# An attention block and a mixture of experts on one core: constants and divisions of the first block moved off SBUF-only operands, LN3 sums set between the last shared takes, ranks set behind one down product

## The chip, the cores and the metric

One core of a Trainium2 chip runs the whole program. The metric is device time in microseconds (us) of one execution; the median of three runs is given. The engines are named as the profile names them: PE is TensorE (PEld its weight loads), DVE is VectorE, ACT is ScalarE, POOL is GpSimd, SP is SyncE, which issues DMAs here.

## The reference

8192 tokens (16 sequences of 512) of 256 values pass through two layers in fp32. Cut to what matters:

```
x = x + attn_block(LN(x))          # attn_block has its own LN, residuals, MLP
  q, k, v = LN'(.) @ wq, wk, wv + b; fq, fk = elu(q)+1, elu(k)+1
  per token: kv[d,e] = sum_h fk[h,d] v[h,e];  k_sum[d] = sum_h fk[h,d]
  attn[h,e] = sum_d fq[h,d] kv[d,e] / (sum_d fq[h,d] k_sum[d] + 1e-6)
  y = q_x + attn @ wo + bo;  y + proj(gelu(fc(LN(y))))
x = x + moe(LN(x))                  # LN3
  2 of 8 experts by gate logits; softmax of the two; silu(g)*u, down
  plus a shared expert: (silu(x@sg_gate) * (x@sg_up)) @ sg_down
```

The sum over heads is inside one token, so a token's attention is a 16 by 16 table of head products: elementwise work of 4096 values per token, which PE cannot do as a matmul.

## The kernel before

The tokens are cut into 16 blocks of 512 (four tiles of 128 tokens each). A software pipeline runs over periods c = 0 to 18: in period c the attention core works on block c, stage b (out projection, LN2, MLP) on block c-1, stage c (gate logits, ranks, shared expert's up product) on block c-2, stage d (shared expert's down product and store) on block c-3. `body(c, j)` exists once for every engine and writes the order of that engine's work by hand; semaphores tie the engines together. `stages(c)` gives `core` (c < 16), `more` (c < 15), `stage_b`, `stage_c`, `stage_d`. After the periods an expert phase of 71 tiles of 256 sorted rows follows; its tables (`tables()`) are made by DVE once the last block's rows have been ranked.

Attention in a steady period: DVE does two of the four tiles and ten of the sixteen heads of a third, POOL the rest. For a tile, a product of 4096 values per token, a sum over 16, a second product and a second sum run one after the other. Period 0 has an order of its own, `first_block()`, on DVE, POOL and PE: DVE does tiles u = 1 and u = 3 (`own_part`), POOL makes the products of two others (`scores`, `mixed`, each one instruction of 4096 values per partition), and PE adds them up with identity matmuls (`pool_sums`, L1578), after which ACT copies the sums back to SBUF (`take_sums`). `den_first` holds the four denominators in PSUM, `inv_first` their reciprocals in SBUF; `divide` multiplies a tile by its reciprocals and writes `attn`. The last `divide` of the first block raises `attn_ready`, on which PE starts period 1 with the transposes of `attn` (L1470).

`constants()` on DVE writes the first free row of each expert (`free_row`, a copy of 8 values, L1337) and the rows of zeros that fill spare space; it stands behind `features(0, 0)`, which gives POOL its first product to make.

In stage c, ACT empties six banks of the shared expert's up product (`take_shared`, L762, alternating Silu and Copy) while PE fills them (L1631). LN3 of a block is `ln3_scales` on ACT: per half block two sums (L784), the mean (L787), two sums of squares (L790), then Ln, Exp and two small products (L793, L797, L800). In period 15 (`core and not more`) both halves stand behind the last take and behind a load of ACT's table for Exp and Ln; the next thing in ACT's order is `take_pair` of period 16 (L753), which PE's out projection (L1484 with `wo_sb`) waits for.

In period 17 (stage c without stage b) PE makes the gate logits (L1616), two tiles of the shared down product (`down`, L1484 with `sgdn_sb`), then `ranks` (L1649, L1651), then the other two tiles. DVE picks the experts from the logits (`choose`, its last instruction L1174 makes `chosen`) and places the rows from the ranks (`place`, `weights`, `tables`, `pad_at` L1353). SP then issues eight copies of spare rows, the first experts' weights and the first two tiles of sorted rows, on which the expert phase starts (transposes L1675, products L1688).

## Time and profile before

| what | value |
|---|---|
| median of 3 runs | 1758.97 us (1758.11 to 1759.81) |
| the profiled execution's own time | 1756.6 us |
| its span, from first to last instruction | 1754.7 us |
| busy share of the span | PE 96%, PEld 70%, DVE 67%, POOL 66%, ACT 52% |
| chain of work that ended last, by engine | PE 87%, ACT 5%, DVE 4%, issue 2%, DMA 1%, SP queue 1% |
| mean granted clock of PE | 0.983 of full speed |

The profiled execution was 2.4 us faster than the median of the runs. Times in rows are from the start of its span. The granted clock is 1.00 at PE's level of 2.4 GHz and 0.50 at its level of 1.2 GHz. The periods end near 1155 us, and the expert phase fills the rest.

### The profile page before, as it was taken

The numbers are of one execution on the slowest core, as the hardware profiler recorded it, in microseconds if no ns is written. First come the engines' busy times: TensorE is split into PE (matmuls) and PEld (weight loads), VectorE is DVE, ScalarE is ACT, GpSimd is POOL, SyncE is SP. The second block draws the span as 40 slices with busy tenths as digits, with TensorE's granted clock in tenths as the row PEclk, the third lists the DMA queues.
The fourth block names the chain that finished last, engine by engine and source line by source line (L and its number), as shares of the span: only waits on it lengthen the run. The fifth ranks groups of instructions, "written<-read, shape, count | busy, mean of one in ns | idle before, by whom it ended". The sixth has DMA issues, their size and how long they took to land.

```text
span 1754.7 us, 25629 instructions
## 1 busy us (share of the span) xinstructions
PE 1682.2 (96%) x7243; PEld 1230.4 (70%) x7289; DVE 1176.5 (67%) x1967; ACT 903.8 (52%) x2240; POOL 1166.0 (66%) x624
## 2 busy tenths in 40 slices
PE   5888999999999999999999997989999999999997
PEld 3655665665665665665665664668888888888886
DVE  7999999999999999999999992222222222222221
ACT  4266667667667667667667636522232232232232
POOL 4779889889899899899889891314333333333333
PEclk9998999999999999999999998999999999999999
DMA  4211111111111111111111111166776766767774
GB/s 150 75 51 63 49 51 47 50 57 40 48 53 43 48 47 49 48 50 47 48 42 55 37 48 37 55 199 154 160 167 153 161 165 153 162 164 154 165 161 78
DMA packets 89455, 157.20 MB, mean 90 GB/s; under 512 B 8896, under 2 KB 72128, under 8 KB 89024
## 3 DMA queue, kind: packets, MB, share of 16 engines
q1 hardware_dynamic: 60512, 112.58, 20.6%
q0 software_dynamic: 28896, 44.06, 14.7%
q8 instruction: 21, 0.34, 0.1%
q14 instruction: 26, 0.21, 0.0%
HBM read 101.79 MB, written 48.56 MB: 86 GB/s over the span
## 4 chain that ended last, share of the span: by engine, by line
PE 87%; ACT 5%; DVE 4%; issue 2%; DMA 1%; SPq 1%; POOL 0%; POOLq 0%; ACTq 0%; DVEq 0%
PE p_b L1484 18%; PE p_b L1538 13%; PE p_b L1688 10%; PE p_b L1699 10%; PE p_b L1631 9%; PE p_q L1688 7%; PE p_q L1456 6%; PE p_v L1688 4%; PE p_v L1456 3%; PE p_b L1470 2%; PE p_xT L1675 2%; ACT rows L706 1%; ACT xmid L706 1%; PE p_xT L1616 1%; DVE prod L1014 1%
## 5 line engine op out<-in xcount | busy, mean ns | idle before, releaser
L654 POOL DMA_INDIRECT out_rows<-prod_pool,prod x142 | 221.2, 1558 | 385.8 <-ACT prod_pool L937 355.4
L523 POOL TENSOR_TENSOR prod_pool<-prod_pool 128x2048 f32<-128x2048 f32 (+1 forms) x180 | 347.6, 1931 | 15.1 <-DVE attn L1064 1.1
L1538 PE MATMUL p_b<-bT,fc_sb 128*128 128x512 f32 x512 | 231.1, 605 | 1.3 <-ACT bT L858 1.3
L1484 PE MATMUL p_b<-proj_sb,hid 128*128 128x256 f32 x1024 | 230.5, 379 | 0.0
L1484 PEld LDWEIGHTS p_b<-proj_sb,hid 128*128 128x128 f32 x1024 | 189.7, 190 | 29.4 <-issue 0.5
L1688 PE MATMUL p_b<-prod,exp_up 128*128 128x256 f32 x840 | 187.1, 379 | 0.0
L1014 DVE TENSOR_TENSOR prod<-p_q,eqk 128x4096 f32<-128x4096 f32 (+1 forms) x47 | 184.0, 3914 | 4.6
L1051 DVE TENSOR_REDUCE qkv<-prod 128x256 f32<-128x4096 f32 (+1 forms) x47 | 183.7, 3910 | 1.6
L1038 DVE TENSOR_TENSOR prod<-p_q,v_dve 128x2048 f32<-128x2048 f32 (+2 forms) x60 | 177.4, 2956 | 1.6
L1023 DVE TENSOR_REDUCE p_q<-prod 128x128 f32<-128x2048 f32 (+2 forms) x60 | 177.4, 2957 | 1.1
L574 POOL DMA_INDIRECT rows_sorted<-rows,slot x128 | 125.3, 979 | 79.0 <-issue 34.5
L1538 PEld LDWEIGHTS p_b<-bT,fc_sb 128*128 128x128 f32 x512 | 97.7, 194 | 113.5 <-issue 106.2
L1631 PE MATMUL p_b<-x3T,sgup_sb 128*128 128x512 f32 x384 | 171.8, 592 | 0.0
L1688 PEld LDWEIGHTS p_b<-prod,exp_up 128*128 128x128 f32 x840 | 156.9, 190 | 19.9
L1418 DVE TENSOR_TENSOR prod_pool<-prod,p_b 128x256 f32<-128x256 f32 x105 | 44.3, 422 | 179.7 <-ACT prod L929 179.7
L537 POOL TENSOR_TENSOR prod_pool<-fqk_pool 128x4096 f32<-128x4096 f32 x16 | 120.8, 7553 | 39.6 <-DVE fqk_pool L995 39.5
L937 ACT ACTIVATE prod_pool<-p_b,prod 128x256 f32<-128x256 f32 x142 | 59.5, 470 | 160.5 <-PE p_b L1699 160.5
L1688 PE MATMUL p_q<-prod,exp_up 128*128 128x256 f32 x576 | 132.5, 384 | 0.8 <-ACT prod L923 0.8
L863 ACT ACTIVATE hid<-p_b,fcb_sb 128x512 f32<-128x512 f32 x128 | 87.9, 687 | 82.8 <-PE p_b L1538 82.8
L1456 PE MATMUL p_q<-wqkv_sb,xnT 128*128 128x512 f32 x256 | 122.6, 601 | 5.7 <-DVE prod L1038 3.1
L544 POOL TENSOR_TENSOR prod_pool<-s_pool,v_pool 128x4096 f32<-128x4096 f32 x16 | 126.2, 7886 | 0.1
L1631 PEld LDWEIGHTS p_b<-x3T,sgup_sb 128*128 128x128 f32 x384 | 69.8, 190 | 75.1 <-issue 71.5
(207 smaller groups left out, 3005.3 us busy)
## 6 DMA issues: line engine op xcount, KB each, us to landing
exp_up<-in_experts SPq DMA_DIRECT2D x71, 768.0 KB, 4.6
prod<-rows_sorted SPq DMA_DIRECT2D x71, 260.0 KB, 2.8
xin<-in_x SPq DMA_DIRECT2D x16, 512.0 KB, 3.4
xres<-in_x SPq DMA_DIRECT2D x16, 512.0 KB, 3.8
xres<-xmid POOLq DMA_DIRECT2D x16, 512.0 KB, 4.6
out_rows<-x SPq DMA_DIRECT2D x16, 512.0 KB, 2.9
exp_dn<-in_experts SPq DMA_DIRECT2D x8, 384.0 KB, 5.5
out_rows<-prod_pool,prod POOLq DMA_INDIRECT x142, 3.8
```

The costliest lines, as they stand in the source:

```text
L523: done(g.tensor_tensor(prod_pool[:, at:at + n * w], prod_pool[:, at:at + n * w], prod_pool[:, at + n * w:at + 2 * n * w], ALU.add))
L654: pool.indirect_dma_start(out=out[:, :], out_offset=bass.IndirectOffsetOnAxis(ap=tok_i[j][:, a:a + 1], axis=0), in_=yg[j][:, a * D:(a + 1) ...
L1014: return v.tensor_tensor(at[:, 0:n * HH].rearrange("p (h g d) -> p h g d", h=n, g=HEADS), p_qk[u % 2][:, 0:n * HD].rearrange("p (h d) -> p ...
L1023: done.later(v.tensor_reduce(p_qk[u % 2][:, lo * HEADS:hi * HEADS], prod[:, lo * HH:hi * HH].rearrange("p (a d) -> p a d", d=HD), AX.X, AL ...
L1038: ins = v.tensor_tensor(prod[:, lo * HH:hi * HH].rearrange("p (h e g) -> p h e g", h=n, e=HD), p_qk[u % 2][:, lo * HEADS:hi * HEADS].rearr ...
L1051: done.later(v.tensor_reduce(qkv[u % 2][:, 0:n].rearrange("p h e -> p (h e)"), prod[:, 0:n * HH].rearrange("p (a g) -> p a g", g=HEADS), A ...
L1456: t_.matmul(bnk[:, 0:hi - lo], xnT[u % 2][:, k, :], wqkv_sb[:, k, lo:hi], start=k == 0, stop=False)
L1484: ins = t_.matmul(o, src[:, k, t * P:(t + 1) * P], w[:, k, :], start=k == 0, stop=bias_at is None and k == chunks - 1)
L1538: ins = t_.matmul(bnk[:], fc_sb[:, k, f * P:(f + 1) * P], bT[:, k, :], start=k == 0, stop=k == KC - 1)
L1631: ins = t_.matmul(bnk[:], sgup_sb[:, k, lo:lo + P], x3T[:, k, :], start=k == 0, stop=k == KC - 1)
L1688: ins = t_.matmul(gu_banks[j][i][:, part * TILE:(part + 1) * TILE], exp_up[j][:, at:at + P], xgT[j][:, c * TILE:(c + 1) * TILE], start=c = ...
L1699: ins = t_.matmul(y_bank[:, h * D:(h + 1) * D], hgT[j][:, i * TILE + h * P:i * TILE + (h + 1) * P], exp_w(e, at, at + D), start=i == 0, st ...
```

## The change

There are four edits. On DVE `constants()` moves in front of `features(0, 0)`. In the first block, the reciprocals of tiles 0 and 2 are taken in place in PSUM (`inverse` on `den_first`), and their divisions read them there; `inv_first` keeps only the two that go with tiles whose sums lie in PSUM. On ACT `ln3_scales` is split into `ln3_sums` and `ln3_finish`, and in period 15 the two sums stand between the takes, the first behind take 1 and the second behind take 3. On PE `ranks` of period 17 stands behind one tile of the down product, with three tiles after it.

```diff
-        inv_first = sb("inv_first", [P, 4 * HEADS])
+        inv_first = sb("inv_first", [P, 2 * HEADS])
...
-            def ln3_scales(c, j, k):
+            def ln3_halves(c, k):
                 tiles = range(TPB // 2 * k, TPB // 2 * (k + 1))
-                half, n = slice(tiles[0], tiles[-1] + 1), 2 * (c - 1) + k + 1
+                return tiles, slice(tiles[0], tiles[-1] + 1), 2 * (c - 1) + k + 1
+
+            def ln3_sums(c, j, k):
+                tiles, half, n = ln3_halves(c, k)
                 wait(act, x1_read, n)
...
+            def ln3_finish(c, k):
+                tiles, half, n = ln3_halves(c, k)
                 act.wait_ge(ln3_var, TPB // 2 * n)
...
                 if stage_b and (more or not core):
-                    ln3_scales(c, j, 0)
-                    ln3_scales(c, j, 1)
+                    for k in range(2):
+                        ln3_sums(c, j, k)
+                        ln3_finish(c, k)
...
+                    if core and not more:
+                        ln3_sums(c, j, 0)
                     take_shared(c, range(2, 4))
+                    if core and not more:
+                        ln3_sums(c, j, 1)
...
                     take_shared(c, range(4, 2 * HCH))
                 if core and not more:
                     table_exp_ln()
-                    ln3_scales(c, j, 0)
-                    ln3_scales(c, j, 1)
+                    ln3_finish(c, 0)
+                    ln3_finish(c, 1)
...
-                def inverses(lo, hi):
-                    done(v.reciprocal(inv_first[:, lo * HEADS:hi * HEADS], den_first[:, lo * HEADS:hi * HEADS]))
...
                 sums_2(1)
-                inverses(0, 1)
+                inverse(den_first[:, 0:HEADS])
                 features(0, 3)
                 done.sync()
-                done(divide(0, 0, qkv[1][:], inv_first[:, 0:HEADS]))
+                done(divide(0, 0, qkv[1][:], den_first[:, 0:HEADS]))
...
                 sums_2(3)
+                inverse(den_first[:, HEADS:2 * HEADS])
                 done.sync()
-                inverses(1, 4)
-                done.later(divide(2, 0, qkv[1][:], inv_first[:, HEADS:2 * HEADS]))
+                done(v.reciprocal(inv_first[:], den_first[:, 2 * HEADS:]))
+                done.later(divide(2, 0, qkv[1][:], den_first[:, HEADS:2 * HEADS]))
                 for n, t, src in ((3, POOL_TILE, p_b3), (4, 1, p_b2)):
                     wait(dve, first_pool, n)
                     ins = divide(t, 0, src[:, 0:D].rearrange("p (h e) -> p h e", e=HD),
-                                 inv_first[:, (n - 1) * HEADS:n * HEADS])
+                                 inv_first[:, (n - 3) * HEADS:(n - 2) * HEADS])
...
             split_bias()
+            constants()
             features(0, 0)
             dve.wait_ge(feat_ready, 1)
             dve.sem_inc(pq_free, 1)
-            constants()
...
                 if stage_d:
-                    down(c, range(TPB - 1 if stage_b else TPB // 2 if stage_c else TPB))
+                    down(c, range(TPB - 1 if stage_b else 1 if stage_c else TPB))
                 if stage_c and not stage_b:
                     ranks(c)
-                    down(c, range(TPB // 2, TPB))
+                    down(c, range(1, TPB))
```

DVE's order at the start of the program, before (a row is the line, the operation, output and inputs, the output's shape and the semaphores waited for; `sg_g` holds the bias that is split, `fqk_pool` is what POOL reads):

```order
L1329 CAST bias_bf<-sg_g 32x512 [waits dve_done]
L990 SCALAR_TENSOR_TENSOR fqk_pool<-eqk,p_q 128x256 [waits qkv_taken,bias_ready]
L995 SCALAR_TENSOR_TENSOR fqk_pool<-eqk,p_q 128x16x16
L1337 COPY free_row<-iota_r 128x8 [waits feat_ready]
L1338 MEMSET rows 128x520 [waits dve_done]
L1339 TENSOR_SCALAR rows<-iota_p 128x1 [waits dve_done]
L1340 TENSOR_SCALAR rows<-iota_p 128x1 [waits dve_done]
L990 SCALAR_TENSOR_TENSOR eqk<-eqk,p_q 128x256 [waits qkv_taken]
```

And in the changed kernel:

```order
L1339 CAST bias_bf<-sg_g 32x512 [waits dve_done]
L1347 COPY free_row<-iota_r 128x8 [waits bias_ready]
L1348 MEMSET rows 128x520 [waits dve_done]
L1349 TENSOR_SCALAR rows<-iota_p 128x1 [waits dve_done]
L1350 TENSOR_SCALAR rows<-iota_p 128x1 [waits dve_done]
L1002 SCALAR_TENSOR_TENSOR fqk_pool<-eqk,p_q 128x256 [waits qkv_taken]
L1007 SCALAR_TENSOR_TENSOR fqk_pool<-eqk,p_q 128x16x16
L1002 SCALAR_TENSOR_TENSOR eqk<-eqk,p_q 128x256 [waits feat_ready,qkv_taken]
```

The four instructions of `constants()` now stand between the last cast of the bias and the first feature of tile 0, ahead of the wait for ACT's first take; lines of the changed kernel are about ten higher.

ACT's order at the end of period 15, before, from the third take of the shared product on (`sg_g`, `sg_u` are the takes, `act_junk` the sums' discarded output):

```order
L762 ACTIVATE sg_g<-p_b 128x512 [waits up_psum,down_psum]
L762 ACTIVATE sg_u<-p_b 128x512 [waits up_psum]
L762 ACTIVATE sg_g<-p_b 128x512 [waits up_psum,down_psum]
L762 ACTIVATE sg_u<-p_b 128x512 [waits up_psum]
L776 ACT_TABLE_LOAD
L784 ACTIVATE act_junk,sum_c<-x_0 128x256 [waits x1_read]
L784 ACTIVATE act_junk,sum_c<-x_0 128x256
L787 ACTIVATE mean_c<-sum_c 128x2 [waits ln3_sum]
L790 ACTIVATE act_junk,square_c<-x_0,mean_c 128x256 [waits ln3_mean]
L790 ACTIVATE act_junk,square_c<-x_0,mean_c 128x256
L793 ACTIVATE sq_c<-square_c,eps 128x2 [waits ln3_var]
L797 ACTIVATE rs_c<-sq_c 128x2 [waits rows_ready,ln3_log]
```

And in the changed kernel, from the same third take on:

```order
L762 ACTIVATE sg_g<-p_b 128x512 [waits up_psum,down_psum]
L762 ACTIVATE sg_u<-p_b 128x512 [waits up_psum]
L787 ACTIVATE act_junk,sum_c<-x_0 128x256 [waits x1_read]
L787 ACTIVATE act_junk,sum_c<-x_0 128x256
L790 ACTIVATE mean_c<-sum_c 128x2 [waits ln3_sum]
L793 ACTIVATE act_junk,square_c<-x_0,mean_c 128x256 [waits ln3_mean]
L793 ACTIVATE act_junk,square_c<-x_0,mean_c 128x256
L762 ACTIVATE sg_g<-p_b 128x512 [waits up_psum,down_psum]
L762 ACTIVATE sg_u<-p_b 128x512 [waits up_psum]
L776 ACT_TABLE_LOAD
L800 ACTIVATE sq_c<-square_c,eps 128x2 [waits ln3_var]
L804 ACTIVATE rs_c<-sq_c 128x2 [waits rows_ready,ln3_log]
```

The sums of the first half stand ahead of these rows, those of the second stand between the fourth and the fifth take, and behind the table load only Ln, Exp and the small products are left. The number of table loads is unchanged.

PE's order in period 17, before, from the last logits on:

```order
L1616 MATMUL p_xT<-gate_sb,x3T 128x8 x7
L1484 MATMUL p_b<-sgdn_sb,sg_g 128x256 [waits shared_h]
L1484 MATMUL p_b<-sgdn_sb,sg_g 128x256 x5
L1651 MATMUL p_xT<-chosen,before_bf 128x8 [waits chosen_ready]
L1649 MATMUL p_xT<-chosen,ones_bf 128x8
```

And in the changed kernel:

```order
L1626 MATMUL p_xT<-gate_sb,x3T 128x8 x7
L1494 MATMUL p_b<-sgdn_sb,sg_g 128x256 [waits shared_h]
L1494 MATMUL p_b<-sgdn_sb,sg_g 128x256 x2
L1661 MATMUL p_xT<-chosen,before_bf 128x8 [waits chosen_ready]
L1659 MATMUL p_xT<-chosen,ones_bf 128x8
```

Three matmul calls of the down product, instead of six, now stand between the logits and the first matmul of the ranks; each call is two matmuls in the trace.

## Rows read from the trace of the kernel before

**Rows 1.** Chain of waits, 15 to 95 us: start us, us, engine, tile, line

```profile
19.86 7.53 DVE free_row L1337
...
70.80 3.36 DVE attn L1064 x3
```

**Rows 2.** Timeline, 0 to 75 us: start, duration, engine, line, operation, idle before

```profile
18.80 0.42 DVE L990 SCALAR_TENSOR_TENSOR fqk_pool<-eqk,p_q 128x256 f32<-128x256 f32 x1 [2.69 <-ACT v_pool L690]
...
19.80 7.54 POOL L537 TENSOR_TENSOR prod_pool<-fqk_pool 128x4096 f32<-128x4096 f32 x1 [16.34 <-DVE fqk_pool L995]
...
19.86 7.51 DVE L1337 COPY free_row<-iota_r 128x8 f32<-128x8 f32 x1
...
22.60 0.38 ACT L700 ACTIVATE sg_u<-p_v 128x256 f32<-128x256 f32 x1
...
28.33 0.41 DVE L990 SCALAR_TENSOR_TENSOR eqk<-eqk,p_q 128x256 f32<-128x256 f32 x1
...
28.42 0.39 ACT L697 ACTIVATE exp_dn<-p_v 128x256 f32<-128x256 f32 x1
...
33.58 0.42 DVE L1092 SCALAR_TENSOR_TENSOR exp_dn<-eqk,p_q 128x256 f32<-128x256 f32 x1
```

**Rows 3.** Timeline, the sums on PE, and the first block's end

```profile
27.40 7.17 PE L1578 MATMUL p_b<-prod_pool,ident 128*128 128x256 f32 x32 [0.28 <-POOL prod_pool L537]
...
42.25 10.07 PE L1578 MATMUL p_b<-exp_dn,ident 128*128 128x256 f32 x32 [4.78 <-POOL exp_dn L537]
...
65.65 7.56 POOL L537 TENSOR_TENSOR prod_pool<-fqk_pool 128x4096 f32<-128x4096 f32 x1 [5.21 <-DVE fqk_pool L995]
...
70.80 2.69 DVE L1064 TENSOR_TENSOR attn<-qkv,inv_first 128x256 f32<-128x256 f32 x1
...
74.21 1.09 PE L1470 MATMUL p_b<-ident,attn 128*128 128x128 f32 x8 [0.37 <-DVE attn L1064]
```

**Rows 4.** Instructions of line 1064: duration ns min/median/max, first and last start us

```profile
L1064 DVE TENSOR_TENSOR attn<-qkv,p_q x45: 320/415/422, 98.3 to 1058.2; 128x256 f32<-128x256 f32 x30, 128x160 f32<-128x160 f32 x15
```

**Rows 5.** Windows: us, busy time (count) of each engine, granted clock, DMA

```profile
42.00:52.00 10.00, 9.75 (x32) 8.12 (x33) 9.83 (x8) 0.09 (x1) 7.76 (x2) 0.69 0.01 2
...
1152.00:1160.00 8.00, 4.47 (x12) 3.50 (x13) 0.37 (x2) 0.60 (x1) 0.00 (x0) 0.63 0.74 258
```

**Rows 6.** Timeline, the end of period 15

```profile
1049.72 0.60 ACT L762 ACTIVATE sg_u<-p_b 128x512 f32<-128x512 f32 x1 [1.06 <-PE p_b L1631]
...
1057.20 1.28 ACT L776 ACT_TABLE_LOAD   x1
...
1064.03 0.29 ACT L793 ACTIVATE sq_c<-square_c,eps 128x2 f32<-128x2 f32 x1
...
1064.98 1.06 ACT L753 ACTIVATE bT<-p_b 128x512 f32<-128x512 f32 x2
...
1065.70 2.05 PE L1484 MATMUL p_b<-wo_sb,bT 128*128 128x256 f32 x4 [5.91 <-ACT bT L753]
```

**Rows 7.** Timeline, period 17 and the start of the expert phase

```profile
1126.04 4.54 PE L1484 MATMUL p_b<-sgdn_sb,sg_g 128*128 128x256 f32 x12 [0.23 <-POOL sg_g L583]
...
1127.90 0.22 DVE L1174 TENSOR_REDUCE chosen<-onehot 128x32 bf16<-128x64 f32 x1
...
1130.42 0.17 PE L1651 MATMUL p_xT<-chosen,before_bf 128*128 128x8 bf16 x1
...
1145.33 5.45 PE L1484 MATMUL p_b<-sgdn_sb,sg_g 128*128 128x256 f32 x24 [1.41 <-DVE sg_g L1385]
...
1154.69 1.09 PE L1675 MATMUL p_xT<-ident,prod 128*128 128x128 f32 x4 [3.92 <-DMA prod<-rows_sorted]
...
1156.62 5.80 PE L1688 MATMUL p_q<-prod,exp_up 128*128 128x256 f32 x16 [0.84 <-ACT prod L923]
```

**Rows 8.** Chain of waits, whole span: shared down, first and last of twelve periods

```profile
283.99 3.99 PE p_b L1484 x18
...
1008.76 3.99 PE p_b L1484 x18
```

## The prediction

> **What bounds the kernel now.** I read the chain of waits first. Its share by engine, in the table above, is 87% PE, so most of the span moves only if PE gets less to do, and this change takes no matmul away. What is left are the stretches in which the chain leaves PE, and I asked for the chain of those stretches. In the first 75 us it runs through DVE, and two of its pieces are strange: a copy of 8 values that takes 7.53 us, and three divisions of 256 values that take 3.36 us [rows 1]. The timeline of all engines beside them explains both. The copy starts 0.06 us after POOL's first product of 7.54 us and ends with it [rows 2]. The first of the three divisions, 2.69 us, starts inside a product of POOL that ends at 73.21 us, and ends 0.28 us after that [rows 3]. Yet 45 divisions of the same shape or smaller that read their divisor from PSUM never took over 0.422 us, in periods in which POOL is busy most of the time [rows 4]. So it is an instruction with both ends, or both inputs, in SBUF that POOL's product holds up. The other two stretches are at 1057 to 1066 us, where PE waits 5.91 us for ACT's `bT` [rows 6], and at 1126 to 1157 us, where the chain goes from the ranks through DVE's tables and SP's DMAs to the expert phase, for whose first rows PE waits 3.92 us [rows 7].
>
> **The change, part by part.** Constants. Between tile 0's features and tile 1's first feature at 28.33 us DVE spends 8.5 us, of which the copy takes 7.51 [rows 2]; the other three instructions fill the 0.96 us from 27.37 to 28.33. In their new place, POOL has nothing to multiply, and DVE waits 2.69 us for ACT ahead of 18.80 us [rows 2]. The four need 0.96 us and one copy of 8 values, which I bound by the 0.41 us of an instruction of 256 values: under 1.4 us, so they are hidden, with 1.3 us of cover to spare.
>
> What is late next? Tile 1's features can start when ACT's copy `sg_u` ends, at 22.98 us. From their start to the feature of tile 2 at 33.58 us DVE needs 5.25 us [rows 2], which would give 28.3 us. But that feature also needs ACT's copy that ends at 28.81 us [rows 2], and ACT's row doesn't hang on DVE. So it starts at 28.85 us: 4.7 us are won of the 8.5, and the rest turns into waits for ACT.
>
> First block, DVE. From there the same instructions follow one on the other. The first division no longer touches `inv_first`, which saves about 0.2 us with the wait that it had ahead, so DVE reaches POOL's product for block 1, at 65.65 us before [rows 3], 4.9 us earlier: at 60.7 us, to end near 68.3 us. The final division stood at 70.80 us; it moves to 66.1 us, as one reciprocal becomes two (0.2 us more, my estimate from a second start of about 0.25 us). It would again fall inside POOL's product. With its divisor in PSUM it costs 0.42 us, the highest of [rows 4], in place of 2.69, which saves 2.27. Sum for `attn_ready`: 4.9 - 0.2 + 2.3 = 7.0 us.
>
> First block, PE. PE must be as early too. It was ready for the transposes 0.37 us ahead of DVE [rows 3], at 73.84 us, so a gain on DVE alone would be worth 0.4 us. What PE waits for on the way is POOL's second product, 4.78 us ahead of 42.25 us [rows 3]; that product starts 4.7 us earlier, as it stands behind tile 2's feature, and the wait is gone. Behind that wait 32 matmuls took 10.07 us at a granted clock of 0.69 over the window, and the same 32 took 7.17 us earlier on, without such a wait [rows 3, 5]: the engine had idled and fell from 2.4 to 1.2 GHz. Without the wait I take 7.17. PE is then ready 4.7 + 2.9 = 7.6 us earlier, at 66.2 us, and DVE's 67.2 decides. At the slow rate PE would be ready 4.7 us earlier. I take 7.0, with 4.7 as the lower end.
>
> From here both engines of period 1 are early by the same amount. Each block costs 65.9 us (724.8 us for eleven periods, [rows 8]), and each wait in them is for an engine that is early as well, so the lead should reach period 15 whole.
>
> LN3 of period 15. From the table load at 1057.20 to `bT` at 1064.98 us ACT needs 7.78 us: the load with its gap 1.30, two finishes of 0.95 (1064.03 to 1064.98) and two rounds of sums of 2.29 [rows 6]. The sums move ahead. ACT's takes of 0.60 us come 1.06 to 1.18 us apart, because it waits for PE (one row of it in [rows 6], four such waits behind take 1), 4.5 us in all for 4.58 us of sums. The first sums go behind the take that ends at 1050.32 us and end at 1052.6; two takes, already due, end at 1053.8; the second sums end at 1056.1, and the last two takes at 1057.3, 0.1 us later than now. Their input needs no new wait, since `x1_read`, which they wait for, already holds PE's third and fourth up products. PE's last up products need the banks of takes 0 and 1 only, so nothing is queued behind the late ones, and POOL's product of the takes has until PE's shared down. Then 1.30 + 1.90 us bring `bT` to 1060.5: 4.5 us earlier. PE's transposes of `attn` end at 1059.8, so ACT remains the last. PE's wait shrinks from 5.91 to 1.4 us. The matmuls behind it ran at half rate for a while (the first four in 2.05 us, [rows 6]); whether they run faster or stay slow longer is open, 1.5 us either way, and I take none of it.
>
> Ranks of period 17. Two tiles of the down product took 4.54 us from 1126.04; one takes 2.27 and ends at 1128.31 us. `chosen` is there at 1128.12, so the ranks start 2.1 us earlier than 1130.42 [rows 7]. DVE's tables, SP's issues and POOL's scatters hang on them and move along. PE does the third tile after the ranks, and its total until 1150.78 us (1145.33 + 5.45) is unchanged. The first rows of the expert phase would come at 1152.6 us instead of 1154.69, so PE is free in time: 2.1 us. Its wait falls from 3.92 to 1.8 us. Behind the longer wait the granted clock is 0.63, and 16 matmuls took 5.80 us [rows 5, 7]. At the rate of the first-block sums (10.07 for 7.17 even with only part of them slow) they would take at most 4.1 us, and at a full doubling 2.9; so up to 2.9 us could come back, and I take half, 1.4, since 1.8 us lies between no wait and the one that lost the clock. By the Trainium skill (TensorE: Matmul & The Clock Gate, Part 1: The HAM clock gate) which matmuls of a kernel come out slow varies from run to run, so that this refund, and that of the first sums, could fail in one run and come in another; the sum by that would lie between 11.3 and 16.4 us. No row here can show it, since one execution was traced.
>
> Sum: 7.0 + 4.5 + 2.1 + 1.4 = 15.0 us. The profiled execution took 1756.6 us, so 1741.6 for one like it. Its runs have a median 2.4 us higher, 1758.97, and I put the same 15.0 below that: **1744.0 us**.
>
> **The rivals.** *PE decides the first block.* If the clock falls there all the same, PE is ready at 69.1 us and the part gives 4.7: 12.7 us, 1746.3. The profile speaks against it, as the idle time ahead of the fall is gone. Chance 0.12. *The lead of the first block is lost in periods 1 to 3*, because a DMA or POOL keeps its own time there: 8.0 us remain, 1751.0. POOL starts on block 1 only 4.9 us earlier [rows 3], but it waits later for DVE. Chance 0.06. *The sums don't fit between the takes*, because ACT is late for them, and the chain still ends 4.5 us later: 10.5 us, 1748.5. The waits of 1.06 us speak against it; 0.05. *The other side: the phase between engines.* In the loop's blocks DVE and POOL share their way into SBUF, as the copy shows. If a lead of DVE over POOL let some instruction fall inside POOL's products in every period, each of the thirteen blocks 2 to 14 would pay. At 1.15 us a block the whole gain is gone, and above 1.4 the kernel is slower; at 1.5 it would take 1763.5. Against it: the divisions that read PSUM are never held up [rows 4], and the periods repeat within a few tenths. Chance 0.07, of which 0.03 slower.
>
> **How the numbers follow.** The forecast has 0.70. Its own range is 1739.5 to 1748.5: the clock's open terms (1.4 for the refund, 1.5 for the out projection, 2.3 for the first sums) don't come together. The range of 1738.5 to 1751 reaches down to all refunds at once and up to the second rival, and leaves out the fourth and some of the scatter between runs (1758.11 to 1759.81). About 0.2%, 3.5 us, can be told from no change. The first four cases are faster by more, 0.93; the phase gives 0.04 the same and 0.03 slower.
>
> **What would show it.** Right: the copy of 8 values at 16 to 18 us in under 0.4 us; no division over 0.6 us in the first block; POOL's second product at 30 us; PE's second sum without a wait and in about 7.2 us; the first transposes of `attn` at 67 us, and the shared down products of the periods 7 us earlier than [rows 8] throughout. Period 15: `bT` some 3.2 us behind the last take's end. Period 17: ranks 2.1 to 2.3 us behind the start of the down product, and PE's wait for the first sorted rows below 2 us. Wrong: a new wait of PE for ACT's takes near the end of period 15, periods longer than 65.9 us, or transposes of `attn` at 69 us behind slow matmuls.

## The result, and the profile after

The changed kernel takes 1744.84 us (median of 4 runs, 1744.11 to 1746.28), the kernel before 1758.54 us on the same chip (4 runs, 1757.98 to 1759.81). The ratio is 0.9922, with a 95% interval from 0.9905 to 0.9939: 13.7 us less, where 15.0 had been forecast. The profiled execution has a span of 1742.7 us, 12.0 us less than before, at a mean granted clock of 0.985.

The page of the changed kernel: busy time by engine, and the chain that ended last, by engine.

```profile
span 1742.7 us, 25628 instructions
...
PE 1680.7 (96%) x7243; PEld 1227.5 (70%) x7289; DVE 1166.9 (67%) x1968; ACT 904.1 (52%) x2240; POOL 1166.9 (67%) x624
...
PE 89%; ACT 5%; DVE 2%; issue 2%; DMA 1%; POOL 1%; SPq 1%; POOLq 0%; ACTq 0%; DVEq 0%
```

DVE's share of the chain is halved; PE's is up because the rest has shrunk. The timeline of the first block in the changed kernel (it answers to [rows 2, 3]):

```profile
16.11 0.17 DVE L1347 COPY free_row<-iota_r 128x8 f32<-128x8 f32 x1
...
17.95 0.42 DVE L1002 SCALAR_TENSOR_TENSOR fqk_pool<-eqk,p_q 128x256 f32<-128x256 f32 x1 [0.62 <-ACT v_pool L690]
...
18.95 7.54 POOL L537 TENSOR_TENSOR prod_pool<-fqk_pool 128x4096 f32<-128x4096 f32 x1 [15.48 <-DVE fqk_pool L1007]
...
22.24 0.42 DVE L1002 SCALAR_TENSOR_TENSOR eqk<-eqk,p_q 128x256 f32<-128x256 f32 x1 [3.37 <-ACT sg_u L700]
...
28.15 0.42 DVE L1101 SCALAR_TENSOR_TENSOR exp_dn<-eqk,p_q 128x256 f32<-128x256 f32 x1 [0.70 <-ACT exp_dn L697]
...
36.84 7.17 PE L1588 MATMUL p_b<-exp_dn,ident 128*128 128x256 f32 x32 [0.21 <-POOL exp_dn L537]
...
59.92 7.56 POOL L537 TENSOR_TENSOR prod_pool<-fqk_pool 128x4096 f32<-128x4096 f32 x1 [7.79 <-DVE fqk_pool L1007]
...
65.15 0.42 DVE L1076 TENSOR_TENSOR attn<-qkv,p_b 128x256 f32<-128x256 f32 x1
...
66.29 1.09 PE L1480 MATMUL p_b<-ident,attn 128*128 128x128 f32 x8 [0.75 <-DVE attn L1076]
```

Read it against the old rows. The copy of 8 values takes 0.17 us, not 7.51, and DVE still has 0.62 us of waiting left behind the constants, where the forecast gave 1.3 to spare (in a second trace of this kernel, `after_again` below, none is left). What is late next is ACT, named by the two waits of 3.37 and 0.70 us, as forecast. PE's second sum starts 0.21 us after the work ahead of it, not 4.78, and takes 7.17 us, not 10.07. The division at 65.15 lies inside POOL's product and takes 0.42 us, not 2.69. The transposes of `attn` start at 66.29 us instead of 74.21: 7.9 us, of which 0.85 is an earlier start of tile 0 in this execution (17.95 for 18.80 us; it lay between 17.2 and 18.8 in all the traces).

Does the lead last? The chain of the changed kernel, the shared down product of the first and the last of the twelve periods (as [rows 8]):

```profile
275.78 3.99 PE p_b L1494 x18
...
1000.68 3.99 PE p_b L1494 x18
```

They stand 8.2 and 8.1 us earlier, and the eleven periods between take 724.9 us for 724.8. Nothing is lost on the way. The end of period 15 in the changed kernel (as [rows 6]):

```profile
1042.14 0.41 ACT L787 ACTIVATE act_junk<-x 128x256 bf16<-128x256 f32 x1
...
1044.31 0.57 ACT L762 ACTIVATE sg_g<-p_b 128x512 f32<-128x512 f32 x1
...
1048.52 0.60 ACT L762 ACTIVATE sg_u<-p_b 128x512 f32<-128x512 f32 x1 [0.20 <-PE p_b L1641]
...
1049.13 1.28 ACT L776 ACT_TABLE_LOAD   x1
...
1052.31 1.06 ACT L753 ACTIVATE bT<-p_b 128x512 f32<-128x512 f32 x2
...
1053.03 1.10 PE L1494 MATMUL p_b<-wo_sb,bT 128*128 128x256 f32 x4 [0.97 <-ACT bT L753]
```

The sums fill the gaps between takes, the last take ends at 1049.12, and `bT` begins 3.19 us behind it (3.2 forecast). PE waits 0.97 us for it instead of 5.91. Period 17 and the start of the expert phase (as [rows 7]):

```profile
1114.16 1.98 PE L1494 MATMUL p_b<-sgdn_sb,sg_g 128*128 128x256 f32 x6 [0.24 <-POOL sg_g L583]
...
1116.29 0.19 PE L1661 MATMUL p_xT<-chosen,before_bf 128*128 128x8 bf16 x1
...
1119.79 13.20 SPq L473 DMA_DIRECT2D rows_sorted<-rows_sorted  x8
...
1133.46 5.45 PE L1494 MATMUL p_b<-sgdn_sb,sg_g 128*128 128x256 f32 x24 [1.42 <-DVE sg_g L1395]
...
1142.53 1.09 PE L1685 MATMUL p_xT<-ident,prod 128*128 128x128 f32 x4 [3.63 <-DMA prod<-rows_sorted]
```

The ranks come 2.13 us after the down product's start, for 4.38 before. But PE's wait for the first sorted rows is 3.63 us, hardly less than 3.92, and the transposes behind it still take 1.09 us. SP's eight issues of spare rows took 13.20 us here; in the trace of before they took 10.91. So in this one execution the gain of the ranks was spent on SP's queue, and whether the edit or chance did that was the first thing to find out.

### The profile page after: what moved, and what is told of

Its sections match the earlier page's. It is cut to its first block, busy times and chain, and to the rows that moved or that the text cites. A ratio compares the mean times of both kernels' runs of the same rounds, so it can differ in the third digit from the quotient of the medians.

```text
span 1742.7 us, 25628 instructions
## 1 busy us (share of the span) xinstructions
PE 1680.7 (96%) x7243; PEld 1227.5 (70%) x7289; DVE 1166.9 (67%) x1968; ACT 904.1 (52%) x2240; POOL 1166.9 (67%) x624
## 4 chain that ended last, share of the span: by engine, by line
PE 89%; ACT 5%; DVE 2%; issue 2%; DMA 1%; POOL 1%; SPq 1%; POOLq 0%; ACTq 0%; DVEq 0%
PE p_b L1494 17%; PE p_b L1548 13%; PE p_b L1698 10%; PE p_b L1709 10%; PE p_b L1641 8%; PE p_q L1698 7%; PE p_q L1466 6%; PE p_v L1698 4%; PE p_v L1466 3%; PE p_b L1480 2%; PE p_xT L1685 2%; PE p_xT L1626 2%; ACT rows L706 1%; ACT xmid L706 1%; PE p_b L1588 1%
## 5 line engine op out<-in xcount | busy, mean ns | idle before, releaser
L523 POOL TENSOR_TENSOR prod_pool<-prod_pool 128x2048 f32<-128x2048 f32 (+1 forms) x180 | 347.9, 1933 | 14.1
```

Of the source, the lines that this page charges most:

```text
L523: done(g.tensor_tensor(prod_pool[:, at:at + n * w], prod_pool[:, at:at + n * w], prod_pool[:, at + n * w:at + 2 * n * w], ALU.add))
```

## The experiments

Times are medians; the ratio is to the kernel before on the same chips. "Gain" is one minus the ratio, times 1758 us.

| kernel | us | ratio (95%) | gain us |
|---|---|---|---|
| `const_only` | 1753.65 | 0.9973 (0.9962 to 0.9984) | 4.7 |
| `div_only` | 1758.03 | 0.9998 (0.9989 to 1.0007) | 0.4 |
| `first_block` | 1751.44 | 0.9960 (0.9946 to 0.9973) | 7.0 |
| `ln3_only` | 1755.32 | 0.9978 (0.9969 to 0.9987) | 3.9 |
| `ranks_only` | 1755.84 | 0.9993 (0.9984 to 1.0001) | 1.2 |
| `no_ranks` | 1746.66 | 0.9945 (0.9933 to 0.9957) | 9.7 |
| `ln3_half` | 1753.51 | 0.9982 (0.9973 to 0.9991) | 3.2 |
| `after_again` | 1741.97 | 0.9919 (0.9906 to 0.9932) | 14.2 |
| `pads_split` | 1739.91 | 0.9893 (0.9878 to 0.9908) | 18.8 |
| `copy_early` | 1746.44 | 0.9932 (0.9918 to 0.9945) | 12.0 |

### The first block: one edit, the other, both

`const_only` is the kernel before with one edit:

```diff
+            constants()
             features(0, 0)
             dve.wait_ge(feat_ready, 1)
             dve.sem_inc(pq_free, 1)
-            constants()
```

> Constants ahead of tile 0's features, divisions as before. If POOL's products hold up divisions whose two inputs lie in SBUF, the last division of the first block still waits: it would start near 66 us, inside POOL's product that ends near 68 us, so that attn_ready comes near 69.3 us and the gain is 4.7 us (3.9 to 5.5). PE's second sum should follow POOL's product without a wait and take about 7.2 us, at a full clock. If the copy alone was the loss and the place of the divisor doesn't matter, the gain is that of the whole first block, 7 us or more, and the last division takes about 0.42 us.

`div_only` is the kernel before with the other:

```diff
-                inverses(0, 1)
+                inverse(den_first[:, 0:HEADS])
...
-                done(divide(0, 0, qkv[1][:], inv_first[:, 0:HEADS]))
+                done(divide(0, 0, qkv[1][:], den_first[:, 0:HEADS]))
...
+                inverse(den_first[:, HEADS:2 * HEADS])
...
-                inverses(1, 4)
-                done.later(divide(2, 0, qkv[1][:], inv_first[:, HEADS:2 * HEADS]))
+                done(v.reciprocal(inv_first[:], den_first[:, 2 * HEADS:]))
+                done.later(divide(2, 0, qkv[1][:], den_first[:, HEADS:2 * HEADS]))
```

> Divisions of tiles 0 and 2 read their divisor from PSUM, constants as before. DVE would be 2.3 us earlier at its last division, but PE is ready for the transposes only 0.4 us ahead of DVE's old time, because its second sum starts after the same wait and runs at half the clock. Expected: no more than 0.4 us, within the noise, and PE no longer waits for DVE at the first transposes. The rival, that DVE alone sets the end of the first block, gives 2.3 us.

`first_block` has both of these diffs and no other.

> Constants and divisions together, nothing else: 7.0 us by the prediction's sum, 8.1 by the shared down products of the changed kernel's trace, which were that much earlier (0.9 of it there already at tile 0's features, which would be an accident of that run). The sum of the two runs of one part each would be about 5 us; that it is more says that DVE and PE have to be early together.

To compare traces without the varying start, I take the distance from tile 0's first feature to the shared down product one period ahead of the first in [rows 8] (at 209.92 us in the changed kernel). It is 198.7 us on average in the four traces without an edit of the first block (197.9 to 199.7), 195.5 in `const_only`, 198.1 in `div_only`, and 191.8 on average in the five with both (191.4 to 192.1; whole, that is, so without `copy_early`). The two edits give 3.2 and 0.6 us alone and 6.9 together, and the 0.6 is no more than the scatter of the traces without an edit, so that `div_only` alone isn't told from no gain.

The timeline of `const_only` shows why one alone falls short:

```profile
60.44 7.55 POOL L537 TENSOR_TENSOR prod_pool<-fqk_pool 128x4096 f32<-128x4096 f32 x1 [8.11 <-DVE fqk_pool L995]
...
65.59 2.68 DVE L1064 TENSOR_TENSOR attn<-qkv,inv_first 128x256 f32<-128x256 f32 x1
...
68.99 1.97 PE L1470 MATMUL p_b<-ident,attn 128*128 128x128 f32 x8 [3.27 <-DVE attn L1064]
```

The division is early and is still held until POOL's product ends at 67.99 us. PE, early by more than DVE because its second sum has already lost the wait for POOL, waits 3.27 us, and its transposes then take 1.97 us where they took 1.09. And the timeline of `div_only`:

```profile
40.67 9.43 PE L1576 MATMUL p_b<-exp_dn,ident 128*128 128x256 f32 x32 [4.77 <-POOL exp_dn L537]
...
69.00 0.42 DVE L1064 TENSOR_TENSOR attn<-qkv,p_b 128x256 f32<-128x256 f32 x1
...
71.45 1.04 PE L1468 MATMUL p_b<-ident,attn 128*128 128x128 f32 x8
```

Here the division costs 0.42 us and DVE is done near 70.1 us, but PE gets to the transposes only at 71.45, from its own work and with no wait: its 4.77 us behind POOL and its slow sum are still there. So the two edits are not alike. Moving the constants shortens both chains, DVE's by less than PE's, and is worth 3.2 us alone. The divisions shorten DVE's chain only, which is worth next to nothing as long as PE's chain ends as late, and 3.7 us (6.9 less 3.2) once the constants have moved.

### What POOL holds up

`copy_early` is the changed kernel with the three other instructions of `constants()` put back behind `features(0, 0)`, where POOL's product runs. Only the copy stays early.

```diff
-            constants()
+            done(v.tensor_copy(free_row[:], iota_r[:]))
             features(0, 0)
             dve.wait_ge(feat_ready, 1)
             dve.sem_inc(pq_free, 1)
+            constants()
```

(`constants()` no longer has the copy.)

> The changed kernel, with only the copy of free_row kept ahead of the first features; the memset and the two tensor_scalars of the constants are back behind them, where POOL's product runs. Theory, that what is held there is an instruction that reads and writes SBUF (as the copy's 7.51 us in the kernel before) and not one without an input: the memset and the two small instructions take under 0.7 us in all, or one of the two small ones alone is held, and the loss against the changed kernel is 0 to 1 us with none held. Rival, that any VectorE instruction with its output in SBUF is held: the first of the three takes up to 7.5 us, the second features start that much later, and about the 4.7 us that moving the constants gave alone are lost (1749 to 1750 us).

The timeline of `copy_early`:

```profile
18.46 7.55 POOL L537 TENSOR_TENSOR prod_pool<-fqk_pool 128x4096 f32<-128x4096 f32 x1 [14.99 <-DVE fqk_pool L1007]
...
18.66 0.49 DVE L1347 MEMSET rows<- 128x520 f32 x1 [0.28 <-DVE fqk_pool L1007]
...
19.18 0.15 DVE L1348 TENSOR_SCALAR rows<-iota_p 128x1 f32<-128x1 f32 x1
...
19.37 0.15 DVE L1349 TENSOR_SCALAR rows<-iota_p 128x1 f32<-128x1 f32 x1
...
21.66 0.42 DVE L1002 SCALAR_TENSOR_TENSOR eqk<-eqk,p_q 128x256 f32<-128x256 f32 x1 [2.14 <-ACT sg_u L700]
```

None of the three is held: 0.49, 0.15 and 0.15 us inside a product of 7.55. The rival falls, and so does a part of my own wording: the two small instructions also read and write SBUF, and they run freely. The first shared down product is 191.4 us behind the first feature, as in the changed kernel. So in the whole move of `constants()` only the copy of 8 values mattered. The median is 1.6 us above the changed kernel's 1744.84, whose interval of ratios it overlaps; in its trace the loss stands at the other end, where PE waits 5.60 us for sorted rows behind SP issues of 14.80 us.

By the Trainium skill (SBUF — State Buffer, section Who interferes with whom) GpSimd uses VectorE's second pair of SBUF ports, and an instruction of VectorE needs that pair if it runs in a mode that takes both ports for one tensor, or if it has two inputs in SBUF while the instruction of GpSimd reads SBUF, as POOL's products do here; whoever comes second is blocked for the whole of the other's instruction, and a reduction never needs the pair. By the Trainium skill (VectorE: DVE Perf Modes, section Mode 2×_2P) a copy or tensor_scalar takes that mode if source and result lie in SBUF and their outermost dimension of more than one value is even in both, or odd and equal in both. The traces agree: held are the copy of 8 values (7.51 us) and the division with both inputs in SBUF (2.68); not held are the tensor_scalars of one value per partition (0.15), the memset (0.49), the reduction from SBUF to SBUF (4.42 us, in the changed kernel at 60.13 us, inside a product of POOL) and the divisions with one input in PSUM (0.42).

### LN3: both halves, or one

`ln3_only` is the kernel before with the ACT edit of the change alone:

```diff
                     take_shared(c, range(2))
...
+                    if core and not more:
+                        ln3_sums(c, j, 0)
                     take_shared(c, range(2, 4))
+                    if core and not more:
+                        ln3_sums(c, j, 1)
...
                     table_exp_ln()
-                    ln3_scales(c, j, 0)
-                    ln3_scales(c, j, 1)
+                    ln3_finish(c, 0)
+                    ln3_finish(c, 1)
```

> LN3's sums of period 15 between the takes, nothing else. If ACT's tail was the last wait there: bT 4.5 us earlier against the last take, gain 4.5 us, plus or minus 1.5 us for PE's clock behind the shorter wait. If PE's transposes of attn or the clock set the end instead, less than 3 us.

`ln3_half` is `ln3_only` with the second half's sums taken out from between the takes again:

```diff
                     take_shared(c, range(2, 4))
-                    if core and not more:
-                        ln3_sums(c, j, 1)
...
                     ln3_finish(c, 0)
+                    ln3_sums(c, j, 1)
                     ln3_finish(c, 1)
```

> Only the first half's sums of LN3 stand between the takes in period 15; the second half's stay behind the table load, nothing else is changed. If ACT's tail is what counts, half of the gain: 2.3 us, and bT 5.5 us behind the last take's end instead of 7.8 or 3.2. If a threshold decides (PE's clock keeps its rate only when the wait is short enough), the gain is nearly all or nearly none.

From the start of the up product to `bT` it is 18.9 us without the edit, 16.6 with half of it and 14.3 with the whole: 2.3 us for each half, the 2.29 us of [rows 6]. In `ln3_half`, `bT` begins 5.5 us behind the last take's end, as expected. To the start of the MLP's first matmuls it is 36.6 to 36.9 us without the edit, 34.0 with half of it and 32.5 with the whole (33.2 in `no_ranks`), so that 3.3 to 4.4 us are still there; by the timed runs it is 3.9 (2.3 to 5.5). The half edit's 3.2 us by the timed runs (1.6 to 4.7) can't be told from 2.3 nor from the whole, so the half rests on the traces. Its rows show what came behind `bT`. Timelines of the out projection and the shared down product of period 16, first in `ln3_half`:

```profile
1060.43 2.04 PE L1495 MATMUL p_b<-wo_sb,bT 128*128 128x256 f32 x4 [3.64 <-ACT bT L753]
...
1067.03 1.04 PE L1481 MATMUL p_b<-ident,rows 128*128 128x128 f32 x8
...
1071.00 4.13 PE L1495 MATMUL p_b<-sgdn_sb,sg_g 128*128 128x256 f32 x18
```

and in the changed kernel:

```profile
1057.00 1.04 PE L1480 MATMUL p_b<-ident,rows 128*128 128x128 f32 x8
...
1061.37 7.09 PE L1494 MATMUL p_b<-sgdn_sb,sg_g 128*128 128x256 f32 x18
```

In `ln3_half`, as in the kernel before, the out projection comes out slow (6.60 us from 1060.43 to 1067.03) and the down product after it quick. With the whole edit the projection runs at full speed (3.97 us from 1053.03) and the down product slow. The two together take 10.7 us in `ln3_half`, 11.1 in the changed kernel and 11.3 in the kernel before (5.46 and 5.82), and 10.7 to 11.8 in all twelve traces: the slow stretch mostly changes its place. That is the open term of the out projection of which I took nothing.

### Ranks: alone, left out, and the whole change again

`ranks_only` is the kernel before with:

```diff
-                    down(c, range(TPB - 1 if stage_b else TPB // 2 if stage_c else TPB))
+                    down(c, range(TPB - 1 if stage_b else 1 if stage_c else TPB))
                 if stage_c and not stage_b:
                     ranks(c)
-                    down(c, range(TPB // 2, TPB))
+                    down(c, range(1, TPB))
```

> Ranks behind one tile of the down product, nothing else. By the prediction 2.1 us, and up to 3.5 with the clock's refund. In the trace of the changed kernel the ranks came 2.2 us earlier against the down product, and SP's eight copies of spare rows then took 13.2 us to issue instead of 10.9, so that nothing was left at the expert phase. If that belongs to the change (SP meets other traffic when it starts earlier), the gain here is 0 to 0.5 us and the eight issues take 13 us again. If it was an accident of that execution, they take 10.9 us and the gain is 2 to 3.5 us.

`no_ranks` is the changed kernel with this diff undone.

> The changed kernel with the ranks back behind two tiles of the down product. If the ranks give nothing: the changed kernel's time, 1744.8 us, a gain of 13.7. If they give 2 to 3.5 us: 1747 to 1748.5 us.

`after_again` is the changed kernel, not edited, on the chips of `no_ranks`.

> The changed kernel once more, beside the runs without its parts: 1744.8 us again. Its trace tells which of three things repeats: tile 0's features 0.85 us earlier than before the change, the half clock at the shared down product of period 16 (7.09 us instead of 5.82), and SP's eight issues of spare rows in 13.2 us. Those that don't repeat are accidents of one execution.

By the timed runs the edit gives 1.2 us alone (-0.2 to 2.8, so not told from nothing) and 4.6 us between `no_ranks` and `after_again`, on the same chip. `no_ranks` came out 0.3 us under the range expected for it, on a chip where the kernel before is 1.3 us quicker than on the first. `after_again` repeats the first trace in what comes ahead: tile 0's feature at 17.64 us, the slow down product of period 16 (7.05 us), and SP's issues (12.81 us). The traces (one execution each, in us; "first rows" is the transposes of the first sorted rows):

| | down start to ranks | SP's 8 issues | down start to first rows | PE's wait for them |
|---|---|---|---|---|
| before | 4.38 | 10.91 | 28.65 | 3.92 |
| `no_ranks` | 4.38 | 11.61 | 28.92 | 4.20 |
| changed | 2.13 | 13.20 | 28.37 | 3.63 |
| `after_again` | 2.13 | 12.81 | 28.42 | 1.93 |
| `ranks_only` | 2.73 | 12.88 | 28.45 | 3.93 |
| `copy_early` | 2.17 | 14.80 | 30.18 | 5.60 |

SP's issues took 12.9 to 14.6 us also in five kernels without this edit (`const_only`, `div_only`, `first_block`, `ln3_only`, `ln3_half`), so the edit did not slow them (13.4 us on average in the four traces with it, 13.0 in the seven without); the execution of before that I worked from was a lucky one at this place, the quickest of eleven. Take SP's time out of the third column, and what is left is 17.3 to 18.0 us in the seven traces without the edit (mean 17.6) and 15.2 to 15.6 in the four with it (mean 15.4): 2.2 us, with no overlap. That is the 2.1 of the forecast, and SP's issues, which vary by nearly 4 us, lie on the path in full. Where the time goes can be seen in part. Ahead of each copy SP's queue runs a register check (SEQ_ASSERT). Its duration in ns (min/median/max), first and last start in us, in the kernel before:

```profile
L472 SPq SEQ_ASSERT  x8: 18/26/31, 1133.2 to 1144.0; - x8
```

and in the changed kernel:

```profile
L472 SPq SEQ_ASSERT  x8: 2/26/697, 1119.2 to 1132.2; - x8
```

The median is the same, and single ones take up to 0.70 us; what holds them, no run shows. The refund of the clock came in `after_again`:

```profile
1134.12 5.45 PE L1494 MATMUL p_b<-sgdn_sb,sg_g 128*128 128x256 f32 x24 [1.41 <-DVE sg_g L1395]
1141.50 0.63 PE L1685 MATMUL p_xT<-ident,prod 128*128 128x128 f32 x4 [1.93 <-DMA prod<-rows_sorted]
1142.97 3.69 PE L1698 MATMUL p_q<-prod,exp_up 128*128 128x256 f32 x16 [0.84 <-ACT prod L935]
```

Behind a wait of 1.93 us the 16 matmuls take 3.69 us; in the changed kernel's first trace, behind 3.63, they take 6.08, and in [rows 7], behind 3.92, 5.80. In ten of the twelve traces they take 5.27 to 6.68 us behind waits of 3.63 us and more; in the other two they take 3.69, behind the 1.93 us here and behind no wait in `pads_split` below. So the refund follows the wait. And the wait was short in `after_again` not because the rows came earlier (28.42 us behind the down start, 28.37 in the changed kernel's first trace), but because PE was late. The first of these rows is PE's shared down product ahead of it in the changed kernel's first trace, the second in `after_again`:

```profile
1116.68 5.06 PE L1494 MATMUL p_b<-sgdn_sb,sg_g 128*128 128x256 f32 x18
```

```profile
1115.60 6.81 PE L1494 MATMUL p_b<-sgdn_sb,sg_g 128*128 128x256 f32 x18
```

It took 1.75 us more, and the wait for the rows was 1.70 us less. The Trainium skill (TensorE: Matmul & The Clock Gate, Part 1: The HAM clock gate) has it that the slow matmuls vary between runs. The traces agree where the waits are alike: behind a wait of 2.48 us for DVE the 8 transposes of `attn` in period 16 took 1.09 us in the changed kernel and 1.97 in `no_ranks`, which runs the same code up to there.

### Taking SP's issues off the path

If SP's queue is what now ends the stretch, half of it given to another queue should pay. `pads_split` is the changed kernel with the first four spare-row copies issued from ACT, ahead of its takes in period 17:

```diff
-            for e in range(EXPERTS):
+            for e in range(EXPERTS // 2, EXPERTS):
...
+                    if not stage_b:
+                        act.wait_ge(pads_at, 1)
+                        for e in range(EXPERTS // 2):
+                            row = act.value_load(pad_at[0:1, e:e + 1], min_val=0, max_val=EXPERTS * REGION - TILE)
+                            act.dma_start(rows_sorted[bass.ds(row, TILE), :],
+                                          rows_sorted[EXPERTS * REGION:EXPERTS * REGION + TILE, :]
+                                          ).then_inc(pads_stored, 16)
                     take_shared(c, range(2))
```

> The changed kernel, with the first four of the eight spare-row copies of period 17 issued from ACT's queue ahead of its takes, and SP issuing only the last four. Theory, that SP's eight issues (12.8 to 14.6 us in the traces so far) are the last wait ahead of the expert phase: SP is done some 6 us earlier, the first sorted rows are read about 2.5 us earlier than in the changed kernel, TensorE's wait for them falls from 3.6 and 1.9 us to about 1 us, and with the clock that it then keeps the kernel gains 2 to 5 us on the changed one (1740 to 1742 us). Rival, that POOL's scatters end this stretch: SP's rows shrink as said, the wait of the first sorted-row transposes stays above 1.9 us, and the gain is under 1 us. Second rival: ACT's four issues hold up its takes of the shared down product, and the down product ends later by what they take.

The timeline of `pads_split`:

```profile
1114.16 2.42 PE L1501 MATMUL p_b<-sgdn_sb,sg_g 128*128 128x256 f32 x6 [0.24 <-POOL sg_g L583]
...
1119.48 4.50 ACTq L904 DMA_DIRECT2D rows_sorted<-rows_sorted  x4
...
1119.91 8.33 SPq L473 DMA_DIRECT2D rows_sorted<-rows_sorted  x4
...
1124.08 0.60 ACT L762 ACTIVATE sg_g<-p_b 128x512 f32<-128x512 f32 x1 [6.91 <-issue]
...
1128.37 0.60 ACT L762 ACTIVATE sg_g<-p_b 128x512 f32<-128x512 f32 x1 [2.72 <-remote]
...
1131.87 1.98 PE L1648 MATMUL p_b<-x3T,sgup_sb 128*128 128x512 f32 x4 [0.87 <-ACT sg_u L762]
...
1135.27 5.45 PE L1501 MATMUL p_b<-sgdn_sb,sg_g 128*128 128x256 f32 x24 [1.41 <-DVE sg_g L1402]
...
1140.55 0.60 PE L1692 MATMUL p_xT<-ident,prod 128*128 128x128 f32 x4
...
1141.99 3.69 PE L1705 MATMUL p_q<-prod,exp_up 128*128 128x256 f32 x16 [0.84 <-ACT prod L942]
```

and SP's waits there, from 1110 to 1150 us (line waited at, what for; us in total, times, longest):

```profile
SPq L481 <- DMA rows_sorted<-rows,slot: 1.4, 1, 1.4
```

The first rows are 26.39 us behind the down start, 2.0 us earlier than in both traces of the changed kernel, PE doesn't wait for them at all, and the 16 matmuls take 3.69 us. At 1739.91 us it is the best of all: 18.4 us under the kernel before, and by the ratios 5.1 and 4.6 us better than the changed kernel's two measurements (the intervals just touch). So issuing half the copies elsewhere pays, but the theory holds only in part. SP's last issue of spare rows ends 14.1 us behind the down start, for 18.8 in the changed kernel, and the first rows gain 2.0 us of these 4.7. The rest of the wait of 3.63 us is gone because PE is later: its last part of the down product starts at 1135.27 us for 1133.46, from the same down start. Of the rivals, the second was right in part: ACT's takes come late (the first 0.5 us, the third, at 1128.37, 1.4 us later than in the changed kernel, behind 2.72 us of idle time whose cause the profile doesn't name), and PE waits 0.57 and 0.87 us for them in the up product (the second is the row at 1131.87). The chain that ended last now runs through ACT and PE's down product there, and no longer through SP. SP's wait of 1.4 us for POOL's scatters is off it; it is 0.8 us in the kernel before and 0.5 in `no_ranks`. SP's four issues took 2.08 us each, for 1.65 when it had eight: half the copies did not halve the time.

## Why the prediction was right, step by step

**First block, 7.0 us forecast.** 6.9 by the distance above and 7.0 by the timed runs of `first_block`. Its steps held: the copy's cost gone, ACT late next, PE's second sum at 7.17 us, the division at 0.42. That DVE and PE would both have to move was shown by the divisions alone, where DVE was early, PE was not, and 0.4 us came of it by the timed runs, and by the constants alone (4.7 by the timed runs, 3.2 by the distance), where both were early and DVE was the later. "PE decides" is refuted: PE waits 0.75 us for DVE at the transposes. The reason that I gave for the copy was too wide, as `copy_early` showed, at no cost to the sum.

**The lead survives the periods.** 8.2 us at the first, 8.1 at the last of the twelve. The rivals of a lead that is lost, and of a phase that costs something in each period, are refuted by that row.

**LN3, 4.5 us forecast.** `bT` moves by 4.6 us, and each half by 2.3; the timed gain is 3.9. "The sums don't fit" is refuted: behind each round of sums one take comes without a wait, and the next (at 1045.08 and 1048.52 us) again waits 0.20 us for PE. The out projection gains its speed and the next product loses it.

**Ranks, 2.1 us forecast.** The ranks moved by 2.25 us, and so did the first rows, by 2.2 us once SP's own time is taken out. Against the one trace that I worked from they moved 0.3 us, since SP took 2.3 us longer. The step that I left out is that SP's issues have no fixed duration. My sign for this step, a wait under 2 us, failed in the first trace (3.63) and held in `after_again` (1.93) by luck, since PE was late there.

**Refund, 1.4 us taken.** In three of four traces with the edit there is none, in the fourth 2.9 us (16 matmuls 6.08 to 3.69 us, transposes 1.09 to 0.63), as much as the most that I had given for it. That is 0.7 on average, half of what I took, and this term was mis-sized. What was off is the wait on which it hangs: I had 1.8 us, and the four traces have 3.63, 1.93, 3.93 and 5.60, because SP's time isn't fixed. Behind a short wait the refund came in full.

**Sum.** 7.0 + 4.5 + 2.1 + 1.4 = 15.0 forecast, 13.7 and then 14.2 by the ratio measured. With the terms as measured it is 7.0 + 3.9 + 2.2 + 0.7 = 13.8, an estimate, since the last two rest on four traces with the edit. The changed kernel's two medians differ by 2.9 us, of which the kernel before shows 1.3 on the same chips; the rest is less than the refund and SP's queue move between executions. That these two make up that scatter is argued, not shown, since only the profiled execution of each kernel has a trace.

## What to carry to other kernels

When a tiny instruction takes exactly as long as a neighbour's big one, look at where its operands lie before moving work: a division with its divisor in PSUM, or a copy ahead of the product, was worth several us here. Where two engines arrive at a meeting point together, follow each edit through both chains before you price it: an edit that shortens one of them alone may be worth nothing until another shortens the other. A queue's issue time is a chain of its own: after everything ahead of it is early, giving part of it to a second queue can pay, and what the engine that issues there loses by it has to be counted, as ACT's takes showed.

## What the runs showed that I had not expected

- The eight copies issued from SP took from 10.91 to 14.80 us in eleven traces, with no edit near them that would explain it; single register checks between them took up to 0.70 us, for 0.02 to 0.03 in the kernel before. In `pads_split`, SP's four took 8.33 us while ACT issued four others in 4.50 us.
- The out projection and the down product behind it took 10.7 to 11.8 us together in all twelve traces, whichever of the two was slow. The wait just ahead did not decide it: the first four matmuls took 1.10 us behind a wait of 0.97 (the changed kernel) and 1.85 behind 0.96 (`pads_split`).
- Both ends in SBUF don't by themselves make an instruction wait for POOL: a tensor_scalar of one value per partition took 0.15 us inside a product that had held a copy of 8 values for 7.51 us.
